# Own transitions multiplied along the chain ahead of the prefix state, and read by eight products summed on TensorE

### What is the reference?

```python
def step(wkv, x):
    d, a, knt, rk, vt, rt = x
    tmp = jnp.einsum('bhj,bhjk->bhk', a * knt, wkv)
    wkv = d[..., None] * wkv - knt[..., None] * tmp[:, :, None, :] + vt[..., None] * rk[:, :, None, :]
    return (wkv, jnp.einsum('bhij,bhj->bhi', wkv, rt))
wkv0 = jnp.zeros((B, H, N, N), queries.dtype)
_, out_t = jax.lax.scan(step, wkv0, xs)
out = jnp.swapaxes(out_t, 0, 1)
bonus = jnp.sum(rh * rkh, -1, keepdims=True) * 0.2 * vh * bonus_mult.reshape(1, 1, H, N)
out = (out + bonus).reshape(B, T, C)
mu = jnp.mean(out, -1, keepdims=True)
var = jnp.mean((out - mu) ** 2, -1, keepdims=True)
out = (out - mu) / jnp.sqrt(var + 1e-06) * ln_g + ln_b
out = out * gate
out = _mlp(out, oW1, ob1, oW2, ob2)
```

### What was edited?

While the own chunks are chained, each unfold now multiplies the transposed move of the chain onto the transitions of that chunk's eight steps (64 columns instead of 8), for all 32 chunks, and ScalarE copies the results ("phi"). The part of the output that the own chain brings is read from the slides by four multiply-and-reduce pairs ("pull_mul", "pull"), spread over the transitions ("push") and summed by eight products ("early_sum"). Once the prefix state is there, it is multiplied by the reads on TensorE ("first_read", "late_read", "v"), VectorE multiplies the result into the eight slices of phi ("phi_mul"), and TensorE sums them ("own_sum"). The stages "turned" 2, "stitch", "onto_own", "joined", "y0" and "through" are gone. The bonus is added by TensorE. `own_turned` shares memory with other early buffers, and `phi`, `reps` and `sums` lie in buffers of the recurrence and of the experts. The counts and places of the filling products, the estimated times and the leads are new, and with them the order of all four engines.

```diff
-WARM = {"start": (10, None), ("in", 0): (5, None), ("wo",): (6, None), ("in", 1): (1, None), ("in", 2): (3, None), ("in", 3): (2, None),
-        ("mid_T", 0): (11, None), ("mid_T", 1): (27, None), ("gate", 0): (1, None), ("blocks",): (30, None), ("back",): (57, None),
-        ("back_T",): (10, None), ("o_hid",): (4, None), ("o_out",): (3, None), ("ffn", 4): (12, None), ("route", 4): (3, None)}
+WARM = {"start": (10, None), ("in", 0): (19, None), ("wo",): (8, None), ("in", 1): (0, None), ("in", 2): (0, None), ("in", 3): (7, None),
+        ("mid_T", 0): (9, None), ("mid_T", 1): (20, None), ("gate", 0): (2, None), ("first_read",): (0, None), ("back",): (0, None),
+        ("back_T",): (4, None), ("o_hid",): (0, None), ("o_out",): (0, None), ("ffn", 4): (0, None), ("route", 4): (0, None)}
...
-FEED_AT, FEED_GAP, FEEDS = 211.0, 1.0, 25
+FEED_AT, FEED_GAP = 200.0, 0.5
+FEED = {17: 2, 20: 2, 21: 1, 25: 1, 27: 1, 30: 2, 31: 2, 38: 1, 39: 1, 40: 1, 41: 1, 42: 1, 43: 1, 44: 1, 45: 1, 46: 1, 47: 1, 48: 1, 49: 1,
...
 def plan_own_chain():
     op("dve", "turned", (1,), ("fin",), ("read", STEPS // READ - 1))
+    op("dve", "own_T", (), ("change", STEPS - 1), ("restart", 0), ("route", QS - 1), ("ffn_low", QS - 1))
     for c in range(NC):
         group = c // GROUP
         if c % GROUP == 0:
             op("pool", "expand", (group,), ("turned", 1), ("hop", c - GROUP - 1) if group >= 2 else None)
-        op("pe", "hop", (c,), ("expand", group), ("unfold", c - 1) if c else None, ("hop_copy", c - 1) if c else ("chain_start",),
-           takes=[(("hops", n), ("hop_copy", NC - 1)) for n in range(2)] if c == 0 else [])
         if c < NC - 1:
-            op("pe", "unfold", (c,), ("hop_copy", c - 1) if c else ("hop", c))
-        op("act", "hop_copy", (c,), ("hop", c), ("hop", c - 1) if c else None)
+            op("pe", "hop", (c,), ("expand", group), ("unfold", c - 1) if c else None, ("hop_copy", c - 1) if c else ("chain_start",),
+               takes=[(("hops", n), ("hop_copy", NC - 2)) for n in range(2)] if c == 0 else [])
+        op("pe", "unfold", (c,), ("own_T",), ("hop_copy", c - 1) if c else ("hop", c), takes=[(("phi", group), ("phi_copy", group))] if c % GROUP == 0 else [])
+        if c < NC - 1:
+            op("act", "hop_copy", (c,), ("hop", c), ("hop", c - 1) if c else None)
+        if c % GROUP == GROUP - 1:
+            op("act", "phi_copy", (group,), ("unfold", c), ("readout", STEPS - 1), ("own_T",))
+def plan_own_reads():
+    op("pool", "sums", (), ("hidden", QS * SLOTS - 1), ("masks",))
+    op("dve", "local_T", (), ("read", STEPS // READ - 1))
+    for n in range(N // 2):
+        op("pe", "rep", (n,), ("own_copy",), ("picks",), ("down", QS * SLOTS - 1), takes=[(("rep", n), ("rep_copy", n))])
+        op("act", "rep_copy", (n,), ("rep", n), ("down", QS * SLOTS - 1))
+    for part in range(2):
+        for b in range(2):
+            op("dve", "pull_mul", (part, b), ("rep_copy", N // 2 - 1), ("hop_copy", HALF * (part + 1) - 3 + b))
+            op("dve", "pull", (part, b), ("pull_mul", part, b))
+    op("dve", "push", (), ("pull", 1, 1), ("unfold", NC - 1))
+    for i in range(N):
+        op("pe", "early_sum", (i,), ("local_T",), ("push",), ("sums",), takes=[(("own_out",), ("back_out",))] if i == 0 else [])
...
-    for i in range(FEEDS):
-        op("pe", "feed", (i,), ("hop", 0), at=FEED_AT + i * FEED_GAP)
+    for i, count in FEED.items():
+        op("pe", "feed", (i,), at=FEED_AT + i * FEED_GAP, takes=[(("feed", i), ("feed", i))])
+        OPS["feed", i].time = NEXT["pe"] + count * FILLER
...
-    op("dve", "turned", (2,), ("hop_copy", NC - 2))
...
-    op("pe", "blocks_T", (), ("blocks", 0), takes=[(("blocks",), ("blocks_copy",))])
-    op("act", "blocks_copy", (), ("blocks_T",))
-    op("pe", "stitch", (), ("blocks_copy",), ("blocks", 1), takes=[(("stitch",), ("stitch_copy",))])
-    op("act", "stitch_copy", (), ("stitch",))
-    op("pe", "onto_own", (), ("stitch_copy",), ("hop_copy", NC - 1), takes=[(("onto_own",), ("joined",))])
-    op("dve", "joined", (), ("onto_own",), ("turned", 2))
-    op("dve", "y0", (), ("joined",), ("read", STEPS // READ - 1))
-    op("dve", "through", (), ("y0",))
-    op("dve", "back_out", (), ("through",), ("bonus",), ("own_cum",))
-    op("act", "gelu_table", (1,), ("stitch_copy",), ("own_gate",))
-    op("pe", "back_turn", (), ("back_out",), takes=[(("back",), ("back_norm", 0))])
+    op("pe", "first_read", (), ("blocks", 0), ("own_copy",), takes=[(("first_read",), ("first_copy",))])
+    op("act", "first_copy", (), ("first_read",))
+    op("pe", "late_read", (), ("blocks", 1), ("own_copy",), takes=[(("v",), ("phi_mul", N - 1))])
+    op("pe", "v", (), ("first_copy",), ("late_read",))
+    for i in range(N):
+        op("dve", "phi_mul", (i,), ("v",), ("phi_copy", NC // GROUP - 1))
+        op("pe", "own_sum", (i,), ("phi_mul", i), ("early_sum", N - 1))
+    op("dve", "back_out", (), ("own_sum", N - 1), ("own_cum",))
+    op("act", "gelu_table", (1,), ("first_copy",), ("own_gate",))
+    op("pe", "bonus_turn", (), ("bonus",), ("v",), takes=[(("back",), ("back_norm", 0))])
+    op("pe", "back_turn", (), ("back_out",), ("bonus_turn",))
     turn("back", 0, ("back_turn",))
     op("pe", "back_T", (0,), ("back_norm", 0), takes=[(("back_T",), ("back_z",))])
     op("act", "back_z", (), ("back_T", 0))
...
+        store = sb("store", P, N * TOK)
+        early_wo, s_init, z_f = store[:, 0:4 * C], store[:, 4 * C:4 * C + SW], store[:, 8 * C:8 * C + TOK]
+        own_turned = store[:].rearrange("p (s i c) -> p s i c", s=STEPS, i=N)
...
+        phi = ring[:].rearrange("p s x -> p (s x)")[:, 0:N * TOK].rearrange("p (i s c) -> p i s c", i=N, s=STEPS)
+        reps = h_buf[:].rearrange("p n x -> p (n x)")
+        sums = s_buf[:].rearrange("p n x -> p (n x)").rearrange("p (i x) -> p i x", i=N)
...
+            def head_sums():
+                pool.wait_ge(*done("hidden", QS * SLOTS - 1))
+                step.inc(pool.memset(sums, 0.0))
+                step.wait()
+                to = s_buf[:].rearrange("p n x -> p (n x)")
+                for i in range(N):
+                    ins = pool.tensor_copy(to[:, i * (P + 1):i * (P + 1) + P - N + 1:N], head_sum[:])
+                    if i < N - 1:
+                        step.inc(ins)
+                ins.then_inc(S["sums"], 1)
...
             def hop_copy(c):
                 act.wait_ge(*done("hop", c))
-                if c < NC - 1:
-                    act.activation(slide(c + 1), hop_bank(c), ACT.Copy).then_inc(S["hop_copy"], 1)
-                else:
-                    for n in range(2):
-                        ins = act.activation(own_moves[:].rearrange("p (m b i) -> p b m i", b=2, i=N)[:, n],
-                                             bank("hops", 1 - n)[:, N + P:N + P + HALF * N].rearrange("p (m i) -> p m i", i=N), ACT.Copy)
-                        if n == 0:
-                            step.inc(ins)
-                    ins.then_inc(S["hop_copy"], 1)
+                act.activation(slide(c + 1), hop_bank(c), ACT.Copy).then_inc(S["hop_copy"], 1)
+            def phi_copy(g):
+                act.wait_ge(*done("unfold", GROUP * (g + 1) - 1))
+                act.wait_ge(*done("readout", STEPS - 1))
+                act.wait_ge(*done("own_T"))
+                act.activation(phi[:, :, :, GROUP * g:GROUP * (g + 1)], bank("phi", g)[:].rearrange("p (s i c) -> p i s c", s=STEPS, i=N), ACT.Copy).then_inc(S["phi_copy"], 1)
+            def rep_copy(n):
+                act.wait_ge(*done("rep", n))
+                act.wait_ge(*done("down", QS * SLOTS - 1))
+                act.activation(reps.rearrange("p (x k) -> p k x", k=N)[:, 2 * n:2 * n + 2, :], bank("rep", n)[:].rearrange("p (k x) -> p k x", k=2), ACT.Copy).then_inc(S["rep_copy"], 1)
...
+            def first_copy():
+                act.wait_ge(*done("first_read"))
+                act.activation(first_v, bank("first_read")[:, 0:TOK], ACT.Copy).then_inc(S["first_copy"], 1)
...
-                if c == NC - 1:
-                    turn_move(c).then_inc(S["hop"], 1)
-                    return
                 if c % GROUP == 0:
                     pe.wait_ge(*done("expand", c // GROUP))
                 mm(hop_bank(c), diagonal[:, c // GROUP % 2, c % GROUP, :], slide(c), start=False, skip_group_check=True).then_inc(S["hop"], 1)
-            def turn_move(c):
-                at = N + P + c // 2 * N
-                return mm(bank("hops", (c + 1) % 2)[:, at:at + N], slide(c)[:, N:N + P], fold_rows[:], skip_group_check=True)
-            def feed(c):
-                if c < NC - 1:
-                    mm(bank("hops", (c + 1) % 2)[:, 2 * TOK - P:], ident[:], ident[:], start=False, skip_group_check=True)
+            def feed(i):
+                dst = take("feed", i)
+                for _ in range(FEED[i]):
+                    mm(dst[:, 0:P], ident[:], ident[:])
             def unfold(c):
                 if c:
```

(153 more changed lines are left out.)

107 lines of the change are left out of this document (43 added, 64 removed), and 16 rows, old and new, of tables (FEED, LEAD).

### What did one profiled run look like?

The page is one execution under the profiler, slowest core; times in us unless marked ns, Lnnn a source line. Parts: engine busy times, 40 slices in busy tenths (PEclk is TensorE's granted clock), DMA queues, the critical chain, the costliest instruction groups (busy, mean ns, idle before and its releaser), DMA issues. The chain is left out here.

```text
span 338.0 us, 6790 instructions; the slowest of 8 cores (336.6 to 338.0 us)
## 1 busy us (share of the span) xinstructions
PE 319.3 (94%) x2513; PEld 304.9 (90%) x2513; DVE 249.7 (74%) x625; ACT 149.3 (44%) x280; POOL 129.4 (38%) x183
## 2 busy tenths in 40 slices
PE   8798899999999999999999899999998599899996
PEld 8578899999999999999999899899987499799996
DVE  3897895436379898699999998889878697233533
ACT  0952431326987369932345934373332200352220
POOL 3398982001124477182533439667730001100000
PEclk9999999999999999999999999999999789999999
DMA  6997000000000000000000000000000000000000
GB/s 153 313 325 241 1 2 2 4 0 2 0 2 0 3 2 1 0 2 3 0 2 0 3 1 2 1 2 1 2 0 2 0 0 3 0 2 0 2 2 16
DMA packets 3776, 9.24 MB, mean 27 GB/s; under 512 B 672, under 2 KB 1312, under 8 KB 3616
## 3 DMA queue, kind: packets, MB, share of 16 engines
q1 hardware_dynamic: 3456, 8.54, 8.2%
q10 hardware_dynamic: 288, 0.28, 0.4%
HBM read 8.69 MB, written 0.13 MB: 26 GB/s over the span
## 5 line engine op out<-in xcount | busy, mean ns | idle before, releaser
L1292 PE MATMUL bank<-z_hi,w_lo 128*128 128x256 f32 x320 | 96.1, 300 | 1.6 <-ACT s_buf L1145 0.8
L1292 PE MATMUL bank<-z_lo,w_hi 128*128 128x256 f32 x320 | 89.8, 281 | 0.0
L1292 PE MATMUL bank<-z_hi,w_hi 128*128 128x256 f32 x320 | 89.7, 280 | 0.0
L1145 ACT ACTIVATE s_buf<-bank 128x512 f32<-128x512 f32 x80 | 47.2, 599 | 85.4 <-DVE h_buf L1734 50.1
L1292 PE MATMUL bank<-w_down,h_buf 128*128 128x128 f32 x640 | 82.1, 276 | 0.4 <-DVE h_buf L1734 0.2
L1292 PEld LDWEIGHTS bank<-w_down,h_buf 128*128 128x128 f32 x640 | 76.5, 191 | 1.6 <-DVE h_buf L1734 1.2
L1734 DVE TENSOR_TENSOR h_buf<-s_buf,bank 128x512 f32<-128x512 f32 x80 | 53.0, 679 | 21.3 <-PE bank L1292 13.4
L1292 PEld LDWEIGHTS bank<-z_hi,w_lo 128*128 128x128 f32 x320 | 60.5, 189 | 2.6 <-ACT s_buf L1145 1.2
L1292 PEld LDWEIGHTS bank<-z_hi,w_hi 128*128 128x128 f32 x320 | 60.5, 189 | 0.2
L1292 PEld LDWEIGHTS bank<-z_lo,w_hi 128*128 128x128 f32 x320 | 60.3, 188 | 0.0
L1292 PE MATMUL bank<-ident 128*128 128x128 f32 x420 | 57.6, 291 | 1.6 <-POOL early L956 1.6
(11 more groups left out here) (244 smaller groups left out, 524.7 us busy)
## 6 DMA issues: line engine op xcount, KB each, us to landing
ring<-in_gate_up SPq DMA_DIRECT2D x4, 512.0 KB, 9.0
w_down<-in_down SPq DMA_DIRECT2D x8, 256.0 KB, 10.7
pack<-in_pack SPq DMA_DIRECT2D x1, 1164.5 KB, 17.7
lanes<-in_gate_up SPq DMA_DIRECT2D x2, 512.0 KB, 11.7
x<-in_x SPq DMA_DIRECT2D x4, 128.0 KB, 5.4
fields<-in_gate_up SPq DMA_DIRECT2D x1, 512.0 KB, 14.3
work<-in_gate_up SPq DMA_DIRECT2D x1, 512.0 KB, 15.2
keep<-in_mask SPq DMA_DIRECT2D x1, 384.0 KB, 17.9
```

What stands on the lines that cost most here:

```text
L1145: act.activation(s_buf[:, g % 2, :], bank("gate", g)[:], ACT.Silu).then_inc(S["silu"], 1)
L1292: return pe.matmul(dst, lhs, rhs, start=start, stop=stop, **kw)
```

### What were the times without the change?

| | us |
|---|---|
| median of 3 executions | 340.79 |
| lowest to highest | 340.70 to 341.24 |
| span of the profiled execution (slowest core) | 338.0 |
| spans of the eight cores | 336.6 to 338.0 |
| TensorE matmul busy | 319.3 (94%) |
| VectorE busy | 249.7 (74%) |
| ScalarE busy | 149.3 (44%) |
| GpSimd busy | 129.4 (38%) |

### What was predicted before the run?

The prediction took the single serial chain from the head blocks' end to the output as the stretch acted on: 11.4 us saved less 3.7 us of added VectorE work gives 7.7 us, so 333.0 us, range 329.0 to 338.0.

### What happened to the run time?

Run time went up by 1.1%.

The changed kernel took 344.35 us (343.91 to 345.30, 4 executions) against 340.75 us of the kernel before: ratio 1.0108, 95% interval 1.0083 to 1.0133. A gain of 7.7 us was forecast; 3.6 us were lost. Every ratio in this document is to the kernel before measured in the same session (its median was 340.75, 340.57 or 340.32 us) and leaves out executions in which one die ran several per cent slower at a lower granted clock. A difference "by the ratios" is the difference of two such ratios times 340.6 us.

A forecast was written before the change was run, and what follows sets the result against it.

The forecast's parts named there:

- The new tail: From the head blocks' end to the output's end: 6.0 us in place of 17.38, a saving of 11.4 us.
- The new order of the engines: Order of instructions on all engines: given no effect in either direction.
- What the change adds: Four pairs of 512 elements, 5.6 us, and the push, 2.29 us: together 7.9 us, all on VectorE.
- The reads and the push: Added VectorE work after the own chain's end, 7.9 us: gaps and waits hide some 4.2, 3.7 stay on the path.
- The turns of the own transitions: Turns of own_T: fall into the expert passes, which TensorE bounds; no cost was entered.
- The strongest way to the other side: Own chain stretched 0.3 us per hop over 31 hops, TensorE's clock falling: gain lost, 342 us; slower given 0.08.

### Why was the prediction wrong?

The new tail saved what it was meant to, nearly; the kernel became slower because the new order put more work into TensorE's in-order queue ahead of instructions that everything else waits for. Two such places are shown by runs, and they are of about the same size (0.7% and 0.8% of the time). One is 14 more filling products ahead of the first transpose: the change raised a count of products with the identity, which only keep TensorE busy, from 5 to 19. The transpose's input lay ready at 5.71 us, but TensorE worked through 29 fillers and started it at 10.97 us, where it had started it at 7.44 us before, and the first gate product came at 41.62 in place of 37.99 us. The other is eight new products that replicate the reads for the own chain, placed ahead of the last front. With the count put back to 5 the changed kernel measured 1.0040 of the kernel before in place of 1.0108; with the replicating products reading in memory order 1.0026; with both 338.27 us, ratio 0.9954 (0.9928 to 0.9980). Either alone leaves it slower than the kernel before, both make it faster. The same 14 fillers put into the kernel before made it take 344.25 us, ratio 1.0113 (1.0080 to 1.0145), as slow as the whole change (344.35 us); that the two agree is a coincidence, since the change has other losses and a gain beside them.

Step by step, as the prediction put it:

- The new order of the engines was given nothing in either direction. This is the step that failed. The counts of the fillers stood in the diff, 5 to 19 at the first input, and the timeline of the kernel before had 15 such products from 1.59 us to 7.44 us with their consumer's input ready at 5.71. At (9.55 - 6.01) / 28 = 0.126 us a record, and two records a product, 14 more cost 3.5 us on a chain without slack. The prediction speaks of filling products only for the clock, and not as work in an in-order queue ahead of a critical instruction. At the end of the kernel 2.3 us of it came back when they were taken out (3.85 us up to the output of the recurrence, 1.4 of it lost again on a core whose clock fell later).
- What the change adds was placed on VectorE alone. That left out the eight products on TensorE that replicate the reads. They were placed between the last prefix pass of the experts and its front, which is on the path to everything behind. They held TensorE for 7.4 us, since each read its moving operand with a step of 128 bytes at 0.445 us a record. Reading in memory order took 0.226 us, brought the front's transpose from 222.40 to 218.64 us (0.4 us of it from an earlier opening), and the kernel from 344.35 to 341.36 us (ratio 1.0026). With the fillers taken out too the change is a gain, of 1.6 us and not the 7.7 forecast.
- The reads and the push were to cost 7.9 us on VectorE, of which 3.7 stay on the path. The size was near and the mechanism wrong. They don't all need the end of the own chain: two of the four pairs ran between the steps, from 242.80 to 246.34 us. From the restart of the last steps to the blocks the changed kernel lost 5.6 us more than the one before (from +8.48 to +14.06): 2.8 within the steps, 3.05 from the last step to the links, and 0.3 won back in the links. But with seven eighths of the reads left out, on top of both repairs, both parts stayed as long to 0.01 us (20.86 and 8.66 us), and VectorE waited for GpSimd and TensorE instead. What paces the steps is TensorE's queue, which has no idle time left there (21.00 of 21 us busy, 17.52 of 18 before). By its timeline 9 more filling products take 1.8 us in that stretch and the wider unfolds 1.1; no run took either out. Behind the steps, the turn of the prefix state on VectorE started 0.03 us after the last step before and starts 2.76 us after it now, behind a read that waits 2.14 us for the last copies of the own chain; on TensorE the spread of the prefix state stood ahead of the last links of the own chain (249.62 us) and now stands behind the last of them (263.88 us). That this order makes the 3.05 us is read from these waits and was not tested by a run that changes it.
- The new tail was to take 6.0 us, a saving of 11.4. Right in mechanism: it took 7.05 us in place of 17.38, a saving of 10.3, of which 1.0 is a fallen clock of the old tail (a core whose clock stood at 1.00 there took 16.38). The start (product, copy, product) took 2.39 us where 1.6 was estimated, the eight products 2.73 where 3.4 was, and the last sum with the scaling 1.50 + 0.42 us where 1.0 was.
- The turns of the own transitions were to cost nothing within the expert passes. That held: from the first gate product to the end of the third prefix pass the changed kernel took 1.1 us less than before.
- The strongest way to the other side was a stretched own chain, by 0.3 us a hop, and a fallen clock, 342 us. It named the right side and little of the reason. The copies of the own chain spread over 51.8 us in place of 48.2, but with the replicating products in memory order over 48.4, so the wider unfolds had not stretched the chain as a whole; beside the last steps they took 0.07 us more each (1.1 us over 16). And the clock did not fall over the links and the tail: 1.00 from 265 to 275 us, and 0.995 over the kernel against 0.989 before, on the slowest cores. It fell once early, to 0.66 from 30 to 35 us on the slowest core, where the kernel before kept 1.00; that delayed little, as the first gate product followed the first transpose by 30.65 us in place of 30.55.

The sum that was measured, up to the end of the output: +2.5 us by the end of the third prefix pass of the experts (3.6 at the first gate product, 1.1 won back on the way), +6.0 from there to the restart of the last steps (3.3 of it undone by the changed read order, the rest not separated), +5.6 from the restart to the blocks, -10.3 in the new tail, which is +3.7 us. Against the forecast (nothing, nothing, +3.7, -11.4) the first two parts missed by 8.5 us, the third by 1.9 and the tail by 1.1.

### What carries over to other kernels?

Price every product that only fills as work: ahead of an instruction whose input is already there, it delays that instruction by its full length; look at when that input is ready before raising a count. When a change moves work off a serial tail onto another engine, find the instruction of that engine's in-order queue that the new work will stand in front of, and ask whether that one is on the path. And before trimming the work of an engine that looks full, check who sets its pace: here a seven-eighths cut changed nothing.

### What did the runs show of the hardware?

- A float32 product of 256 columns took 0.445 us a record with its moving operand read in steps of 128 bytes, and 0.226 us in memory order. The Trainium skill, "SBUF — State Buffer", section "Door 1: The DMA port swizzle", states that reads of SBUF keep full rate only while successive accesses hit the same line of 16 bytes. By that rule a step of 128 bytes pays on every element, and the trace agrees. The write became less regular in the faster form, so the gain is the read's.
- The same section says that any non-contiguous pattern in PSUM slows products significantly. Here the measurement differs: the kernel with the read in memory order writes the bank with no two successive elements adjacent (steps of 128 and 8 elements), and its records last 379 ns and follow at 0.226 us, like those of other products of 256 columns that write in line. The measurement decides for float32.
- Less work on TensorE can cost its own clock. With the replicating products cut to 8 columns TensorE was busy for 3.81 of 5 us, its clock then stood at 0.73 (a mix of 2.4 and 1.2 GHz) for the next 5 us, and the products of the front behind it, 8 records of 256 columns, took 3.26 us where the changed kernel had them in 1.99. Seven of eight cores had this fall; the eighth, busy for 3.76 of the same 5 us, kept 1.00, and was 1.4 to 1.7 us shorter in this stretch.
- The clock can fall on some cores only. Where the fillers of the opening were taken out, two of eight cores had their clock at 0.83 in the ten microseconds in which the last expert pass begins, and one of them took 339.7 us where a core without it took 338.4; a kernel measured by its slowest core pays for this in full. In the kernel before, seven of eight cores had a fall between 265 and 275 us, which made the old tail 17.38 us on the slowest core (clock 0.66) against 16.38 on the one without it.
